# A smaller batch of layer-norm scalars, block 1's masks one step later, and twelve dummy products fewer in the first stage

## What was changed

The layer-norm scalars of tile pairs 4 and 5 are computed in two batches, that of pair 5 still ahead of the third load of the adjacency. The masks of block 1, groups 1 to 3, are made at steps 1, 2, 3 in place of 0, 1, 2. In PE's loop of the first stage, round 5 keeps four dummy products, each behind another wait, and rounds 6, 7 and 8 have none.

```diff
-    MASK_AT = {(1, g): g - 1 for g in range(1, G)}
+    MASK_AT = {(1, g): g for g in range(1, G)}
...
-    NORM_BATCHES = [(0,), (1,), (2,), (3,), (4, 5), (6, 7)]
+    NORM_BATCHES = [(0,), (1,), (2,), (3,), (4,), (5,), (6, 7)]
...
             load_adj(0, 0)
             load_adj(0, 1)
             norm_scalars(4)
+            norm_scalars(5)
             load_adj(0, 2)
-            norm_scalars(5)
+            norm_scalars(6)
             load_adj(0, 3)
...
             for k in range(len(TURNED) + 1):
                 if k < len(TURNED):
                     turn_h(k)
                 if k == 0:
                     pe.wait_ge(spread_taken, 1)
+                elif k == 5:
+                    pe.wait_ge(stats_ready, 10)
+                    fill(1)
+                    pe.wait_ge(shift_ready, 5)
+                    fill(1)
+                    pe.wait_ge(h_full_ready, 9)
+                    fill(1)
+                    pe.wait_ge(h_full_ready, 10)
+                    fill(1)
+                    sum_dots(4)
+                    continue
+                elif k > 5:
+                    sum_dots(k - 1)
+                    continue
                 else:
                     pe.wait_ge(h_full_ready, 2 * k - 1)
                     fill(1)
                     pe.wait_ge(h_full_ready, 2 * k)
                     fill(2)
                     sum_dots(k - 1)
                 fill(1)
```

## What the kernel has to compute

```python
h = jnp.maximum(_layernorm(x, axis=-1), 0.0)
s_src = jnp.einsum('bnh,h->bn', h, attn_w_src)
s_dst = jnp.einsum('bnh,h->bn', h, attn_w_dst)
scores = s_src[:, :, None] + s_dst[:, None, :] + attn_b[0]
scores = jax.nn.leaky_relu(scores, negative_slope=0.2)
adj = adj.astype(jnp.float32) + jnp.eye(N)[None]
scores = jnp.where(adj == 0, -jnp.inf, scores)
attn = jax.nn.softmax(scores, axis=-1)
out = x + jnp.einsum('bij,bjh->bih', attn, h)
```

## Where the time went without the edit

| | before |
|---|---|
| time, median of 3 | 220.41 us (219.86 to 221.32) |
| the profiled execution's own time | 219.51 us |
| its span, slowest core (core 4) | 217.7 us (cores: 215.8 to 217.7) |
| granted PE clock, by core | 0.997 to 1.000 |
| PE busy | 209.5 us, 96% |
| DVE busy | 168.0 us, 77% |
| ACT busy | 139.9 us, 64% |
| POOL busy | 38.1 us, 17% |
| chain that ended last, by engine | PE 78%, DVE 4% |

### Its profile

The page is one execution under the profiler, slowest core; times in us unless marked ns, Lnnn a source line. Parts: engine busy times, 40 slices in busy tenths (PEclk is TensorE's granted clock), DMA queues, the critical chain, the costliest instruction groups (busy, mean ns, idle before and its releaser), DMA issues.

```text
span 217.7 us, 4656 instructions; the slowest of 8 cores (215.8 to 217.7 us)
## 1 busy us (share of the span) xinstructions
PE 209.5 (96%) x1790; PEld 118.4 (54%) x1790; DVE 168.0 (77%) x309; ACT 139.9 (64%) x211; POOL 38.1 (17%) x65
## 2 busy tenths in 40 slices
PE   6997999899999999999999999999999999999992
PEld 2485854355555555555565555555555555555550
DVE  2569999899899999999994989999536996532014
ACT  3395999688899659959983849795518374441000
POOL 2475950350000065000001500000024000000000
PEclk9999999999999999999999999999999999999999
DMA  6899999999992029999400991100009920000005
GB/s 149 285 317 196 127 172 231 180 160 191 207 166 48 0 46 176 146 206 204 101 0 0 146 231 63 47 0 3 3 3 163 222 97 3 0 3 0 3 0 193
DMA packets 14266, 24.42 MB, mean 112 GB/s; under 512 B 1059, under 2 KB 7971, under 8 KB 14244
## 3 DMA queue, kind: packets, MB, share of 16 engines
q0 software_dynamic: 9472, 15.47, 45.1%
q1 hardware_dynamic: 4624, 8.65, 11.8%
q10 hardware_dynamic: 148, 0.01, 0.0%
HBM read 21.24 MB, written 4.19 MB: 117 GB/s over the span
## 4 chain that ended last, share of the span: by engine, by line
PE 78%; DVE 4%; issue 1%; DVEq 1%
PE acc L917 23%; PE acc L913 23%; PE acc L912 23%; PE acc_rest L936 3%; PE acc_rest L932 3%; PE acc_rest L934 3%; DVE best L601 1%; DVE dot_junk L561 1%; DVEq L86 0%; PE acc L1008 0%; DVE d_max L634 0%; PE turn_ps L858 0%; PE turn_ps L860 0%; PE turn_ps L886 0%; PE turn_ps L870 0%
## 5 line engine op out<-in xcount | busy, mean ns | idle before, releaser
L913 PE MATMUL acc<-h_lo,prob_hi 128*128 128x460 f16 x256 | 91.4, 357 | 0.0
L912 PE MATMUL acc<-h_hi,prob_hi 128*128 128x460 f16 x256 | 91.3, 356 | 0.0
L917 PE MATMUL acc<-h_hi,prob_lo 128*128 128x460 f16 x256 | 90.6, 357 | 0.0
L465 ACT ACTIVATE prob<-score,dots 128x512 f32<-128x512 f32 x63 | 42.8, 716 | 21.1 <-DVE score L699 21.0
L714 DVE SCALAR_TENSOR_TENSOR prob_lo<-prob,prob_hi 128x1024 f16<-128x1024 f32 x30 | 36.6, 1220 | 12.3 <-ACT prob_hi L480 12.3
L480 ACT ACTIVATE prob_hi<-prob 128x1024 f16<-128x1024 f32 x30 | 31.7, 1057 | 16.0 <-PE acc L917 13.8
L917 PEld LDWEIGHTS acc<-h_hi,prob_lo 128*128 128x128 f16 x256 | 24.5, 97 | 25.2 <-DVE prob_lo L707 0.5
L912 PEld LDWEIGHTS acc<-h_hi,prob_hi 128*128 128x128 f16 x256 | 24.7, 97 | 18.8
L913 PEld LDWEIGHTS acc<-h_lo,prob_hi 128*128 128x128 f16 x256 | 24.8, 97 | 18.7
L332 POOL DMA_DIRECT2D mask<-gate_row x11 | 14.4, 1796 | 116.3 <-ACT gate_row L445 105.5
L411 ACT ACTIVATE open_d<-mask,dots 128x512 f16<-128x512 f16 x48 | 30.8, 707 | 0.2 <-DVE mask L579 0.2
(11 more groups left out here) (90 smaller groups left out, 204.1 us busy)
## 6 DMA issues: line engine op xcount, KB each, us to landing
mask<-in_adj POOLq DMA_DIRECT2D x16, 512.0 KB, 17.0
mask<-gate_row POOLq DMA_DIRECT2D x11, 512.0 KB, 8.7
x_sb<-in_x SPq DMA_DIRECT2D x8, 512.0 KB, 10.4
out<-x_sb SPq DMA_DIRECT2D x16, 256.0 KB, 3.2
h_hi<-h_full POOLq DMA_DIRECT2D x5, 256.0 KB, 9.8
w_src_b<-in_w_src SPq DMA_DIRECT2D x1, 256.0 KB, 5.4
score<-in_w_dst ACTq DMA_DIRECT2D x1, 2.0 KB
score<-in_b ACTq DMA_DIRECT2D x1, 0.0 KB
```

The costliest lines, as they stand in the source:

```text
L465: nc.scalar.activation(prob[:, q % 2, half, :], score[:, q % 2, half, :], ACT.Exp, bias=dots[:, j, 0:1]).then_inc(prob_ready, 1)
L912: nc.tensor.matmul(out_main, p_hi, hi[:, 0:MAIN], start=start, stop=False)
L913: nc.tensor.matmul(out_main, p_hi, lo[:, 0:MAIN], start=False, stop=False)
L917: return nc.tensor.matmul(acc[(FIRST[b] + w) % BANKS][:, 0:MAIN], p_lo, hi[:, 0:MAIN], start=False, stop=stop)
```

## Timing with the edit

New time over old: 1.0085, so slower.

The kernel after takes 221.92 us (median of 7 runs, 221.54 to 222.37) against 220.39 us for the kernel before on the same chips (7 runs, 219.44 to 221.32). The ratio of the runs is 1.0085 with a 95% interval of 1.0059 to 1.0111: slower by 0.85%, between 1.3 and 2.4 us. The two medians by themselves are 1.5 us apart, 0.7%, which lies inside that interval.

What follows compares the result with a forecast made beforehand. PE was taken to bound the main stage from 42 us, its start set by DVE's search. Terms of 0.0 to -0.2, 0 and 0.0 to -0.5 us summed to about -0.3 us: 220.1 us, range 218.9 to 222.6.

Steps and rivals of the forecast that it cites:

- the zero: First stage, term two: removing twelve dummy products, 2.5 us of PE work, gains 0, as PE waits for ACT's copies.
- the strongest way to the other side: From 23 to 29 us: clock falls to 1.2 GHz, splitting products take twice their time, main stage 2 to 4 us late, 223 us.
- a stretch, 18 to 22 us on one core: First stage, argument against a clock fall: PE was busy 2.83 of 4 us there and kept 1.00.
- the half that the prediction expected PE to be busy there: First stage without the dummies: PE is busy perhaps half of 23 to 29 us, where it was busy all of it.
- Its price, 2 to 4 us: Products that split h: at 1.2 GHz they start the main stage 2 to 4 us late.
- at most 0.2 us comes back: First stage, term one: the split batch passes DVE only its wait for h_full, 0.0 to -0.2 us.
- The 2.56 us of idle time ahead of tile 8: First stage: ACT's idle time before it normalises pair 4, 2.56 us, is the most the split batch can return.
- the term, 0.0 to -0.5 us: Block 1's preparation, term three: later masks take about 0.7 us from DVE's step 0, saving 0.0 to -0.5 us.

Runs made afterwards that it cites:

- two variants of it: The kernel after with the twelve dummy products put back: 220.79 us, ratio 1.0021; the kernel after with six more dummy products left out: 220.98 us, ratio 1.0020.

## Review

### Why the prediction was wrong

The prediction was 220.1 us, about 0.3 us faster. The kernel became slower, by 1.3 to 2.4 us.

**The main cause.** The kernel is slower because twelve dummy products of the first stage were left out, and PE's clock fell for it. Without them PE had gaps from 22 us on; on all eight cores the granted clock fell to 0.50 (1.2 GHz), from 28 to 34 us on the slowest core. The products that split `h` then took up to twice their time: from their first to PE's transpose of the search's result they took 10.65 us on the mean of the cores, against 8.98 us before. They ended after DVE's search, which had bounded the start of the main stage before. The transpose came 1.65 us behind the search's end, against 0.25 us before, and DVE waited for it. The main stage began at 43.23 us and not at 41.66 us. With the twelve dummy products left out alone the kernel took 221.92 us against 220.34 us for the kernel before, ratio 1.0090 (1.0055 to 1.0125), as much as the whole change. With them put back into the changed kernel it took 220.79 us, ratio 1.0021 (1.0001 to 1.0042); the clock was 1.00 from 22 to 38 us on all cores, and the main stage began at 41.86 us.

**The dummy products.** The prediction priced their removal at zero, because PE waits for ACT's copies in those rounds and finishes no sooner. PE did finish no sooner: the first product that splits `h` starts at 28.85 us on the mean of the cores, against 28.89 us before. But the zero is the step that failed: it counted the work that was removed and took the clock as given. In its place the runs showed a loss of about 1.4 us (the start of the main stage, 43.23 us, against 41.86 us with the dummies back). The prediction did name this mechanism as the strongest way to the other side, with 223 us, and gave slower by over 1% a chance of 0.22; it put it aside with a stretch, 18 to 22 us on one core, in which PE was busy 2.83 of 4 us and kept the full clock. Such a share proves nothing: the kernel after was busy 3.03 and 3.11 of 4 us from 22 to 30 us, and its clock was down to 0.50 from 28 us on. That is also more than the half that the prediction expected PE to be busy there. Its price, 2 to 4 us, was above the 1.4 us too: the clock was back by 31 to 34.5 us and the rest of the splitting products ran at full speed, so they took 1.7 us longer.

**The split batch.** The prediction said that ACT would reach tile 12 earlier and wait there for the last batch's shift, so that at most 0.2 us comes back. The runs agree, though they can't tell 0.2 us from nothing: with the split alone the kernel took 220.10 us, ratio 0.9993 (0.9978 to 1.0008), and seven of eight cores had a new wait of 0.27 to 0.42 us ahead of tile 12. The 2.56 us of idle time ahead of tile 8 that it took as an upper bound was that of one core; five others had 0.26 to 0.91 us, and with the split alone tile 8 starts only 0.1 us earlier on the mean of the cores. DVE's wait for the adjacency of its first mask was 0.48 us on the mean in that kernel, against 0.11 us before. It is not shown to come from the split, as it was 0.53 us with only the dummy products left out; and it isn't what made the kernel slower, as it was 0.51 us with the dummies back in the changed kernel.

**The masks.** The prediction had the later masks save up to 0.5 us of PE's waits for low parts. Those waits did shrink, from 0.6 to 0.3 us, but the term, 0.0 to -0.5 us, has the wrong sign: the masks cost 0.3 us. From the first product of the main stage to the end, four kernels with the later masks (the masks moved alone, the whole change, and two variants of it) last 175.67 to 175.73 us, and three without (the kernel before, and it with only the batch split or only the dummies left out) 175.37 to 175.40 us. The mask that left step 0 had filled a gap in which DVE otherwise waits for ACT, 0.81 us with the masks moved alone. One step later it stands ahead of the searches: the first search of block 1 starts 0.30 us later, and PE's wait for block 1's best scores grew from 0.2 to 0.7 us. The ratio with the masks moved alone, 1.0003 (0.9984 to 1.0022), is too wide to show 0.3 us; that rests on the traces.

**The sum.** The mean span of the cores grew from 217.06 to 218.93 us, by 1.87 us: 1.57 us in the start of the main stage and 0.30 us behind it. Of the 1.57 us, 0.24 us is a search that ends later, no more than it scatters between the kernels. The rearranged dummies of round 5 were not tried alone; with the twelve back, the main stage starts 0.2 us later than before, which is all that they and the split batch can have cost there in that execution. What length of gap, or how few dummy products, the clock would have borne stays open.

### What to carry to other kernels

A dummy product that PE has time for may cost nothing and can still be what the next stage's speed hangs on: before taking it out, look at which PE work follows it and how much slack that has at half the clock. Price such a removal by the clock, not by the work, and don't take one short stretch with a low busy share that kept the clock as proof that another will. Work that fills a wait for free can be worth more where it stands than a step later, even if the step later relieves a wait that the profile shows.

### What the runs showed of the hardware

- The clock fell with PE recorded busy for three quarters of the time: 3.03 and 3.11 of 4 us, and no single wait for ACT above 1.2 us from 22 to 30 us on core 2 (0.97 and 0.89 us on the matmuls themselves). The clock fell on all eight cores of each of the three kernels without the twelve products, and on no core of the four with them.
- How long the clock stayed low differed within one execution, and not how low it was: in the kernel after every core stood at 0.50, from 28 or 28.5 us to 31 or 31.5 us on the four cores with a mean clock of 0.992, and for 6 to 6.5 us, between 26 and 34 us, on the four with 0.980 to 0.984.
- The whole schedule from the first main product on repeats within hundredths: the turn of block 1's best scores starts 31.93 or 31.94 us behind it on all eight cores of the kernel before. A change of 0.3 us there is read from a trace, where the timed ratios can't show it.
